# Graph layers on one core: GpSimd waits for four slots of a gather ring of eight at once

## What was changed

GpSimd waits once in front of the first gather of each quad, for all four slots that the quad will overwrite, and issues the other three gathers with no wait. The first eight gathers wait for no slot, as before. The wait on `fit_ok`, which is long fulfilled by then, also stands once a quad.

```diff
                 for c in range(chunks):
-                    used = in_reg(pool, at_chunk + c - RING + 1)
-                    pool.wait_ge(fit_ok, 1)
-                    if not first or c >= RING:
-                        pool.wait_ge(z_pe, used)
+                    if c % QUAD == 0:
+                        used = in_reg(pool, at_chunk + min(c + QUAD, chunks) - RING)
+                        pool.wait_ge(fit_ok, 1)
+                        if not first or c >= RING:
+                            pool.wait_ge(z_pe, used)
                     if c == 0:
                         pool.wait_ge(idx_ok, indexed)
                     nc.gpsimd.indirect_dma_start(
```

## The computation

```python
h = jnp.maximum(_layernorm(x, axis=-1), 0.0)
weight = jnp.einsum('rb,bio->rio', w_comp, bases)        # 32 relations from 8 bases
h_rel = jnp.einsum('ni,rio->rno', h, weight)
msg = h_rel[etype, src] * norm
out = jax.ops.segment_sum(msg, dst, num_segments=n_nodes)
x = x + (out + h_bias)
```

## Baseline

| | |
|---|---|
| time, median of 3 | 1733.46 us (1732.55 to 1734.11) |
| profiled execution, its own time | 1733.43 us |
| its span | 1731.3 us |
| busy, share of the span | PE 86%, DVE 58%, POOL 56%, ACT 17% |
| gathers of h on GpSimd (L678) | 313, from 48.9 to 457.2 us, mean 956 ns, 299.2 us busy |
| matmuls of the stage (L802) | 2504, from 56.0 to 461.7 us, 349.9 us busy |
| issue of a gather to its landing | 3.6 us median, 2.5 to 4.4 |

### Its profile

The page is one execution under the profiler, slowest core; times in us unless marked ns, Lnnn a source line. Parts: engine busy times, 40 slices in busy tenths (PEclk is TensorE's granted clock), DMA queues, the critical chain, the costliest instruction groups (busy, mean ns, idle before and its releaser), DMA issues. The chain is left out here.

```text
span 1731.3 us, 25098 instructions
## 1 busy us (share of the span) xinstructions
PE 1492.8 (86%) x6537; PEld 929.1 (54%) x6538; DVE 1002.4 (58%) x2741; ACT 286.2 (17%) x736; POOL 962.8 (56%) x1012
## 2 busy tenths in 40 slices
PE   2888888888797997999899998888777777999999
PEld 1777777777542333434466764444444444566465
DVE  8766666666476886777442336666666664531111
ACT  4200000000000000000522223233333323611100
POOL 4677777777406776777677217777777773000000
PEclk9999999999898998999999988999999987999999
DMA  3677676677561224322200013222222222000001
GB/s 122 181 202 202 194 202 200 201 202 202 163 191 47 67 68 140 104 77 70 89 23 25 27 42 103 64 64 64 64 64 65 69 65 23 1 25 1 25 25 36
DMA packets 94434, 164.38 MB, mean 95 GB/s; under 512 B 20043, under 2 KB 48256, under 8 KB 94384
## 3 DMA queue, kind: packets, MB, share of 16 engines
q0 software_dynamic: 45424, 108.47, 22.4%
q1 hardware_dynamic: 33728, 29.73, 5.5%
q10 hardware_dynamic: 15232, 25.52, 4.9%
HBM read 145.94 MB, written 17.70 MB: 95 GB/s over the span
## 5 line engine op out<-in xcount | busy, mean ns | idle before, releaser
L751 POOL DMA_INDIRECT u<-u_rows,at x324 | 315.9, 975 | 160.5 <-issue 98.3
L802 PE MATMUL ps<-spread,gath 128*128 128x128 f32 x2504 | 349.9, 286 | 58.5 <-DMA gath<-h_rows,idx 43.3
L722 POOL DMA_INDIRECT slots<-att,idx_s x313 | 312.3, 998 | 123.5 <-issue 93.1
L802 PEld LDWEIGHTS ps<-spread,gath 128*128 128x128 f32 x2504 | 306.6, 192 | 101.7 <-issue 62.4
L678 POOL DMA_INDIRECT gath<-h_rows,idx x313 | 299.2, 956 | 106.9 <-issue 57.7
L1059 PE MATMUL ps<-base_t,z 128*128 128x512 f32 (+1 forms) x640 | 317.8, 620 | 11.7 <-DMA base_t<-in_bases_dram 6.4
L1238 DVE TENSOR_TENSOR z<-z,ps 128x512 f32 x313 | 214.8, 686 | 82.2 <-PE ps L802 67.8
L952 PE MATMUL ps<-msg,hot 128*128 128x256 f32 x648 | 187.8, 440 | 83.7 <-DVE msg L1545 83.4
L952 PEld LDWEIGHTS ps<-msg,hot 128*128 128x128 f32 x648 | 133.8, 216 | 154.2 <-issue 135.2
L859 PE MATMUL ps<-hs,adj 128*128 128x512 f32 (+3 forms) x400 | 165.8, 414 | 2.8 <-issue 2.8
L859 PE MATMUL ps<-hl,adj 128*128 128x512 f32 (+3 forms) x400 | 158.2, 395 | 0.0
(11 more groups left out here) (228 smaller groups left out, 1616.1 us busy)
## 6 DMA issues: line engine op xcount, KB each, us to landing
base_t<-in_bases_dram ACTq DMA_DIRECT2D x64, 256.0 KB, 2.6
slots<-zero_t SPq DMA_DIRECT2D x6, 896.0 KB, 5.7
at<-slots SPq DMA_DIRECT2D x21, 256.0 KB, 2.6
u<-u_rows,at POOLq DMA_INDIRECT x324, 2.5
att<-in_attr_dram SPq DMA_DIRECT2D x79, 64.0 KB
gath<-h_rows,idx POOLq DMA_INDIRECT x313, 3.6
slots<-att,idx_s POOLq DMA_INDIRECT x313
z<-in_x_dram SPq DMA_DIRECT2D x9, 256.0 KB, 5.0
```

The source lines that it names most:

```text
L722: nc.gpsimd.indirect_dma_start(out=slots, out_offset=bass.IndirectOffsetOnAxis(ap=idx_s[0:r, turn_of, at_quad * QUAD + c:at_quad * QUAD + ...
L751: nc.gpsimd.indirect_dma_start(out=u[:, s8 % QUAD, c, :], out_offset=None, in_=u_rows, in_offset=bass.IndirectOffsetOnAxis(ap=at_i[:, c, D ...
L802: last = mm(bank[:, k * P:(k + 1) * P], gath[:, h_slot, k * P:(k + 1) * P], s_of.rearrange("p b d -> p (b d)"), start=True, stop=True)
```

## Forecast, written ahead of the run

GpSimd was taken to set the pace in the gather stage. Dropped waits 0, the stall at the ninth gather 3.2 and late landings 0.6 sum to 3.8 us, giving 1737.2 us, range 1734.4 to 1741.5.

## On the chip

New time over old: 1.0012, so close to no change.

The changed kernel takes 1735.16 us (median; 1733.35 to 1739.18), the kernel before, timed beside it, 1733.86 us (1729.92 to 1737.58). The ratio is 1.0012, 95% interval 1.0007 to 1.0017: slower by 2.1 us, between 1.2 and 2.9.

What follows compares the result with a forecast made beforehand.

Steps and rivals of the forecast that it cites:

- The waits that are dropped save nothing: Two waits ahead of three gathers in four already look free, gaps being 0.30 us without them too: 0 us gained.
- The ninth gather starts near 62.8 us, 3.2 us late: At the stage's start the ninth gather needs the first four chunks done, so it starts 3.2 us later.
- GpSimd is the slowest engine, so the stall isn't won back within the stage: From the ninth gather on GpSimd sets the pace, so nothing wins the 3.2 us back.
- In the steady state the stricter wait has a slack of about 1.1 us, and late landings break it now and then, 0.6 us in all: A quad's first gather needs chunks up to five back; slack some 1.1 us, late landings cost 0.6 us in all.
- The sum, 3.8 us more: Whole kernel: 0 + 3.2 + 0.6 = 3.8 us more, from 1733.46 to 1737.2 us.
- Slower by over 0.2%: Outcome class for the whole kernel's time, given a chance of 0.56.
- the band of no change: Outcome class for the whole kernel's time, within 0.2% of before, given a chance of 0.38.
- The rival that the fewer waits save time: Waits hold 0.05 us of each gap; 234 gathers give back 12 us, 1725.5 us; faster by over 0.2% had 0.06.

## Looking back

### Why the prediction was right, and what was mis-sized

The main cause: the change costs one stall at the start of the gather stage. GpSimd issues gathers of h into eight slots before TensorE has begun. With one wait for four slots, the ninth gather must wait until TensorE has done the first four chunks, and it started at 62.81 us in place of 59.59. The last gather then came at 460.1 us in place of 457.2, and the kernel took 2.1 us more (1.2 to 2.9). With this one wait made stricter alone, all others as before, the kernel took 1736.44 us against 1733.39, ratio 1.0020 (1.0011 to 1.0028); with waits for four slots everywhere but at the start it took 1733.01 us against 1733.39, ratio 1.0000 (0.9991 to 1.0008).

- *The waits that are dropped save nothing.* Right. The gap between gathers is 0.30 us with a wait, without one, and with four pairs of them. The Trainium skill says why this can be: in "Perfetto Trace Analysis", section "DMA Instruction — SWDGE (GPSIMD)", an instruction waits for its semaphores in a queue of its own while the sequencer is free to decode the next. The unchanged gaps agree with that.
- *The ninth gather starts near 62.8 us, 3.2 us late.* Right: 62.81 us, 3.22 us late, read from the VectorE instruction that the same four chunks release. There is some luck in the last digit: the gather started 0.50 us behind the start of that instruction, not 0.3, but the instruction came at 62.31 us, 0.21 earlier than in the trace before. (At TensorE's first matmul six gathers had started, not seven; nothing hangs on it.)
- *GpSimd is the slowest engine, so the stall isn't won back within the stage.* Right in the main: the last gather was 2.9 us late. With the wait made stricter still, for all eight chunks, the ninth gather was 7.4 us late and the last one 7.2. But in each of the three traces with a stall at the ninth gather the delay shrinks by 0.4 to 0.6 us between the seventeenth gather and the twenty-first: there the seventeenth takes 0.97 to 1.03 us, in the three traces without any stall before it 1.28 to 1.46. Why it does isn't known.
- *In the steady state the stricter wait has a slack of about 1.1 us, and late landings break it now and then, 0.6 us in all.* The mechanism is there, once in this trace: the twelfth gather landed 5.6 us after its issue, and the seventeenth, which now needs it, came 0.52 us late (a gap of 1.30 us in place of 0.78; with the ninth wait alone made stricter it was 0.78). Behind that there is nothing: over 76 to 460 us the idle time of GpSimd is 0.34 us a gather before and after. How often a landing is as late can't be told from one trace, and with waits for four slots from the seventeenth gather on the time was that of the kernel before, so the size of the term isn't shown. The slack itself was put too high: a released gather starts about 0.7 us after the end of the matmuls, which leaves 6.25 - 4.8 - 0.7 = 0.75 us, an estimate from these rows. When the wait was made one chunk stricter, which takes 1.25 us from it, the quads lost 0.43 us each and the kernel 32.6 us, so the slack is there but small (1.25 - 0.43 = 0.82 us by this count).
- *The sum, 3.8 us more.* Too high: 2.1 us was measured. In the two traces the delay is 3.2 us at the ninth gather, 3.9 at the seventeenth, 3.4 at the twenty-first and 2.9 at the last; the stage ends 3.11 us later, and the store of the output at the end is issued 2.66 us later. The rest lies within what single executions of one kernel differ by (1729.9 to 1737.6 us before), and whether later stages regularly absorb part of a stall isn't settled. The stall itself varies too: the ninth gather started at 63.19 us in the trace of the kernel with that one wait changed.
- *Slower by over 0.2% was called the likeliest.* The measured 0.12% lies in the band of no change, which had 0.38. The range held, the likeliest class did not. Adding an uncertain cost to one that was well read pushed the sum over the bound (3.5 us here; 3.2 alone is 0.18%).

The rival that the fewer waits save time, 12 us at 0.05 us of each gap, is out: the gaps are the same to 0.01 us with the waits, without them and with three more pairs.

### What to carry to other kernels

A wait for four slots of a ring of eight also leaves only four transfers to run ahead, and this is paid where the producer starts well before the consumer: look at the first wait that bites, and keep the single waits for the first lap. In the steady state, compare the age of the slot waited for (here 6.25 us) with the time from issue through the matmuls to the released start (here 4.8 + 0.7 us); one chunk less cost 0.43 us a quad, 32.6 us in all. Don't expect time from removing waits that are already fulfilled; look at the gap of the same instruction where it has none.

### What the runs showed of the hardware

- Three more pairs of fulfilled waits ahead of an indirect DMA on GpSimd left its gap at 0.30 us.
- The 114th gather stands behind a gap of 2.07 to 2.45 us in all seven traces (198.52 us before, 201.86 us after), whatever the waits are, and in the trace before TensorE then waits 2.17 us for its data. The cause isn't known; it is about as large as the change's effect.
- The first matmuls of the stage take 421 ns (median of 18 between 56 and 60 us), later 275 ns. That is why the first four chunks take until 62 us, and it lengthens the stall: 18 matmuls stand in these 4.0 us, 35 in the 3.7 us from 62.3 us on. TensorE had been idle for 2.4 us before them, and the granted clock reads 1.00, the upper level of 2.4 GHz, throughout. With the ninth gather made to wait for all eight chunks TensorE was idle for 4.6 us until 70.90 us, and its matmuls then took 421 ns again (median of 17 up to 74.5 us); there the granted clock reads 0.50, the lower level of 1.2 GHz. So at the start of the stage the matmuls run as they do at the lower level, though the column shows the upper one; why it does stays open. In the changed kernel the wait of 1.97 us at 72.30 us slowed nothing: 275 ns behind it, at 1.00. The Trainium skill has, in "TensorE: Matmul & The Clock Gate", Part 1, that the engine runs at 1.2 GHz when it comes from idleness and at 2.4 GHz after sustained work. The trace with the 4.6 us of idleness agrees with that; at the start of the stage only the durations fit it, and the granted clock column doesn't show it.
